# Attention with a fused feed-forward on eight cores: where the maxima are rounded and sent, where their matmuls queue, and how the products with V are spread

## The chip, the cores and the metric

The kernel runs on one Trainium2 chip, on all 8 of its cores, and each core computes one of the eight batches. The time is that of the slowest core, in device microseconds (us). The kernel before has a median of 212.14 us over three runs (211.81 to 213.5).

## What is computed

Per batch, x holds 256 channels by 512 positions (and is at once the residual, 256 rows of 512).

```
Q, K, V = x projected by Wq, Wk, Wv          # 16 heads of 16
att = Q K^T / 4 + b, masked keys at -1e30    # 512 x 512 per head
y = softmax(att) V                           # 256 x 512
gate, up = y @ Wg^T, y @ Wu^T                # 4096 each; weights are 4-bit codes
inter = gelu_tanh(gate) * up                 #   times a scale per 32
out = x + inter @ Wd^T
```

## The kernel before

Each engine has its own program, written out by hand, and they meet in semaphores. Work on numbers that need more than 16 bits is split in a high and a low half of 16 bits each.

**Attention** goes by duos: duo d holds two heads, one in each half (64 rows) of the stacks q_stack and k_stack; there are 8 duos (0 to 7), and two of them make a quad (4 heads), for which the products with V share one bank of PSUM. Softmax needs the largest score of each query first. So scores are computed twice. A *maxima tile* (`max_tile`, line 736, 8 per duo) is a matmul of 128 queries against all 512 keys into one of two banks, and VectorE reduces it to a column of `maxima` (`reduce_tile`, L596). When a duo's 8 columns are there, TensorE transposes them (`transpose_maxima`, L748), ScalarE rounds them to 16 bits (`max_high`, L445), VectorE takes the rest as low half (`max_low`, L600), and two small DMAs issued from ScalarE's queue (`move_maxima`, L452) put both into rows of q_stack. From then on the *score* matmuls of that duo (`score_half`, L760, keys by queries, into one of two pairs of banks) give the scores with the maxima already taken off, and ScalarE takes the exponential of 1,024 columns at once (`exponentials`, L462). The products with V (`product_v`, L782) take the exponentials of both duos of a quad, in 4 steps of two halves (half a product is 4 matmuls of the program, 8 records in the trace). ScalarE copies a quad's sums (`copy_av`, L468), TensorE transposes them (`transpose_y`, L797), VectorE divides (`normalise`, L607 and L610).

A duo has 4 steps k. Maxima tiles run 16 tiles, two duos, ahead of the scores, two a step, up to duo 5. Within a step TensorE executes, in order: a first score matmul S1 (upper half of the array), a first maxima tile M0, half a product or nothing, the second score matmul S0 and the second maxima tile M1, then in step 0 the transpose of the next duo's maxima, and a second half product in some steps. The table `pv_halves` gives 5 halves to an even duo and 3 to an odd one. M of tile n waits for the reduction of tile n−2; S1 waits for the exponential two steps back, and at k = 0 for the maxima's DMAs (semaphore `max_in`).

VectorE does the two reductions of a step in a row, and `max_low` behind them at k = 0. ScalarE does exponential 0, `max_high`, exponential 1, then issues the two DMAs.

SyncE's queue loads the scales of the weights pair by pair; the first loads wait until maxima of duo 2, 3, 5 and 6 have landed. GpSimd makes the first two pairs of weights, VectorE the others.

After duo 6, a mixed stretch computes duo 7 together with first pieces of the **feed-forward** part (`gate_or_up`, L868 to L870). That runs 16 pairs of tiles, TensorE without pause, to the end.

Of the kernel before, what the change touches and what calls it, by code (L numbers as in the profile page):

```python
# [26 lines left out]
DUOS = NHEAD // 2  # L27
# [37 lines left out]
def build(nc, x, mask, bias, w_qkv, packed, scales, out):  # L65
# [3 lines left out]
    with ctx:  # L69
# [191 lines left out]
        def step_tiles(d, k):  # L261

            first = TILES + AHEAD + 2 * (TT * d + k)
            return [n for n in range(first, first + 2) if n < TILES * DUOS]
# [143 lines left out]
        def _(act):  # L408
# [33 lines left out]
            def max_high(d):  # L442
                act.wait_ge(max_t, d + 1)
                wait_from(act, max_in, 32 * d)
                nc.scalar.activation(max_rows[:, 0, :], p_misc[0:TILES, 0:P], ACT.Copy,  # L445
                                     scale=-1.0 / MAX_K).then_inc(max_hi_s, 1)
# [8 lines left out]
            def exponentials(d, k):  # L455

                g, i = divmod(d, 2)
                act.wait_ge(score_mm, TT * d + k + 1)
                wait_from(act, av_done, TT * (g - 1) + k + 1)
                if d == 0 and k == 0:  # L460
                    act.wait_ge(any_set, 2)
                nc.scalar.activation(p_exp[:, k, :, i], psum[:, 2 * (k % 2):2 * (k % 2) + 2, :], ACT.Exp,  # L462
                                     scale=any_scale[:, :]).then_inc(exp_done, 1)

            def copy_av(g):
                act.wait_ge(av_done, TT * g + TT)
                wait_from(act, y_t, g)
                nc.scalar.copy(av_sb[:, :], p_av).then_inc(av_out, 1)  # L468
# [31 lines left out]
            for d in range(DUOS):  # L500
                for k in range(TT):
                    if k == AV_STEP and d % 2 == 0 and d > 0:
                        copy_av(d // 2 - 1)
                    exponentials(d, k)
                    if k == 0 and d + 1 < DUOS:
                        max_high(d + 1)
                    if k == 1 and d + 1 < DUOS:
                        move_maxima(d + 1)
            copy_av(QUADS - 1)

# [23 lines left out]
        def _(dve):  # L534
# [107 lines left out]
                    qk_low(4)  # L642
            for d in range(DUOS):
                for k in range(TT):
                    for n in step_tiles(d, k):
                        reduce_tile(n)
                    if k == 0 and d + 1 < DUOS:
                        max_low(d + 1)
                    if k == Y_STEP and d % 2 == 1 and d > 1:
                        normalise(d // 2 - 1)  # L650
                if d == DUOS - 2:
                    decode(2)
                    vector_codes(2)
# [38 lines left out]
        def _(pe):  # L692
# [72 lines left out]
            def scores(d, k):  # L765

                score_half(d, k, 1)
                score_half(d, k, 0)

            def product_v(g, k, half):  # L770
# [14 lines left out]
                if half == 1:  # L785
                    last.then_inc(av_done, 1)


            pv_halves = {(0, 0): [(-1, 1, 1), (-1, 2, 0)], (0, 1): [(-1, 2, 1)], (0, 2): [(-1, 3, 0), (-1, 3, 1)],
                         (1, 1): [(0, 0, 0)], (1, 2): [(0, 0, 1)], (1, 3): [(0, 1, 0)]}  # L790

            def transpose_y(g):
                pe.wait_ge(av_out, g + 1)
# [24 lines left out]
            for n in range(TILES + AHEAD):  # L818
# [5 lines left out]
                at = n % TT  # L824
# [10 lines left out]
            for d in range(DUOS - 1):  # L835
                for k in range(TT):
                    tiles = step_tiles(d, k)
                    halves = [(d // 2 + quad, step, half) for quad, step, half in pv_halves.get((d % 2, k), [])
                              if d // 2 + quad >= 0]
                    score_half(d, k, 1)  # L840
                    for n in tiles[0:1]:
                        max_tile(n)
                    for at in halves[0:1]:
                        product_v(*at)
                    if d < 2 and not halves:
                        nc.tensor.matmul(psum[0:1, 2 * (k % 2), :], one, one.broadcast_to([P, T]), start=True, stop=True)
                    score_half(d, k, 0)
                    for n in tiles[1:2]:
                        max_tile(n)
                    if k == 0:  # L850
                        transpose_maxima(d + 1)
                    for at in halves[1:2]:
                        product_v(*at)
                    if k == Y_STEP and d % 2 == 1 and d > 1:
                        transpose_y(d // 2 - 1)

# [33 lines left out]
            first_rows, last_rows, all_rows = slice(0, P), slice(P, C), slice(0, C)  # L890
            d, g = DUOS - 1, QUADS - 1
# [3 lines left out]
            gate_or_up(0, 0, first_rows, (0,))  # L895
            scores(d, 1)
            gate_or_up(0, 0, first_rows, (1,))
            product_v(g, 0, 0)
            product_v(g, 0, 1)
            scores(d, 2)  # L900
            transpose_y(g - 1)
            product_v(g, 1, 0)
            product_v(g, 1, 1)
            scores(d, 3)
            gate_or_up(0, 1, first_rows, (0,))
            for k in (2, 3):
                product_v(g, k, 0)
                product_v(g, k, 1)
            gate_or_up(0, 1, first_rows, (1,))
            gate_or_up(1, 0, first_rows, (0,))  # L910
            transpose_y(g)
# [78 lines left out]
```

## Time and profile before

| | us |
|---|---|
| median of 3 runs | 212.14 |
| profiled execution, its own time | 211.72 |
| span of its slowest core (core 6) | 209.9 |
| spans of the eight cores | 208.5 to 209.9 |
| TensorE busy on core 6 | 200.8 (96%) |
| VectorE busy | 161.1 (77%) |
| ScalarE busy | 110.9 (53%) |

A row of the trace's timeline gives start and duration in us, engine (PE is TensorE, PEld its weight loads, DVE VectorE, ACT ScalarE, POOL GpSimd; a q behind it, as in ACTq, is the queue that issues DMAs), line of the kernel, what is written and read, how many instructions were merged into the row (xN), and in brackets how long the engine had been idle and what ended that. Ends of matmuls are modelled, so starts are the better numbers. The granted clock of TensorE is a share of 2.4 GHz: 1.00 or, at 1.2 GHz, 0.50; a mean between them is a mix.

### The profile page before, as it was taken

To read this page: it belongs to the slowest core of one execution; us is meant where nothing else is said; L and a number is where in the kernel's file an instruction comes from. 1 tells how busy PE (TensorE), PEld (TensorE's weight loads), DVE (VectorE), ACT (ScalarE), POOL (GpSimd) and SP (SyncE) were. 2 spreads that over 40 slices of the span, in tenths; PEclk is the share of its full clock that TensorE was granted. 3 is DMA by queue.
4 is the path that set the end of the run, shared out by engine and by line. 5 is a ranking of instruction groups with operands and counts; after the bars stand their busy time and mean duration, and the time that the engine had idled before them with its cause. 6 is when DMAs were issued, how large, how long until landed. Compare 5 with 4: busy or idle time off the path is not lost.

```text
span 209.9 us, 4049 instructions; the slowest of 8 cores (208.5 to 209.9 us)
## 1 busy us (share of the span) xinstructions
PE 200.8 (96%) x1694; PEld 131.2 (63%) x1694; DVE 161.1 (77%) x213; ACT 110.9 (53%) x111; POOL 45.6 (22%) x31
## 2 busy tenths in 40 slices
PE   8999898898999999999999999999999999999993
PEld 2454242222323256988878878878878878878872
DVE  6799958888989695869889878878878878755122
ACT  3776717777776883476634742742742742711210
POOL 6530099107999922000000000000000000000000
PEclk9999959999999999999999999999999999999999
DMA  5737030364415045071854773573573563300002
GB/s 133 203 92 227 27 124 1 152 149 119 113 23 132 1 112 118 1 166 25 190 125 81 172 176 84 119 171 82 125 182 81 116 150 73 80 0 3 0 0 102
DMA packets 8262, 21.14 MB, mean 101 GB/s; under 512 B 1347, under 2 KB 5251, under 8 KB 8244
## 3 DMA queue, kind: packets, MB, share of 16 engines
q1 hardware_dynamic: 7488, 19.73, 38.8%
q0 software_dynamic: 432, 0.99, 1.4%
q8 instruction: 13, 0.21, 0.4%
q10 hardware_dynamic: 324, 0.17, 0.3%
q14 instruction: 5, 0.04, 0.1%
HBM read 17.96 MB, written 1.32 MB: 92 GB/s over the span
## 4 chain that ended last, share of the span: by engine, by line
PE 85%; DVE 5%; ACT 5%; issue 3%; ACTq 0%
PE psum L868 13%; PE psum L869 13%; PE psum L870 13%; PE psum L782 7%; PE psum L883 7%; PE psum L884 7%; PE psum L882 7%; PE psum L760 5%; PE psum L736 4%; ACT p_exp L462 3%; PE psum L717 2%; DVE maxima L596 2%; PE psum L709 2%; PE psum L811 1%; PE psum L701 1%
## 5 line engine op out<-in xcount | busy, mean ns | idle before, releaser
L868 PE MATMUL psum<-y_hi,w_ring 128*128 128x256 f16 (+1 forms) x288 | 72.1, 261 | 0.0
L870 PE MATMUL psum<-y_hi,w_ring 128*128 128x256 f16 (+1 forms) x288 | 72.0, 261 | 0.0
L869 PE MATMUL psum<-y_lo,w_ring 128*128 128x256 f16 (+1 forms) x288 | 72.0, 261 | 0.0
L585 DVE TENSOR_TENSOR w_ring<-code,scale_in 128x3072 f16<-128x3072 f16 x28 | 47.9, 1751 | 0.0
L596 DVE TENSOR_REDUCE maxima<-psum 128x1 f32<-128x512 f32 x64 | 41.6, 683 | 4.9 <-PE psum L736 4.2
L462 ACT ACTIVATE p_exp<-psum,any_scale 128x1024 f32<-128x1024 f32 x32 | 35.3, 1118 | 12.4 <-PE psum L760 12.1
L440 ACT CAST code<-code 128x3072 f16<-128x3072 fp8e4 x15 | 41.2, 2747 | 0.0
L523 ACT CAST in_hi<-inter 128x512 f16<-128x512 f32 x16 | 9.9, 618 | 42.9 <-DVE inter L666 42.9
L868 PEld LDWEIGHTS psum<-y_hi,w_ring 128*128 128x128 f16 x288 | 28.2, 98 | 3.6 <-issue 1.1
L869 PEld LDWEIGHTS psum<-y_lo,w_ring 128*128 128x128 f16 x288 | 28.2, 98 | 2.6
L870 PEld LDWEIGHTS psum<-y_hi,w_ring 128*128 128x128 f16 x288 | 28.2, 98 | 2.5
L884 PE MATMUL psum<-w_ring,in_lo 128*128 128x256 f16 (+1 forms) x96 | 29.6, 308 | 0.0
L882 PE MATMUL psum<-w_ring,in_hi 128*128 128x256 f16 (+1 forms) x96 | 29.6, 308 | 0.0
L883 PE MATMUL psum<-w_ring,in_hi 128*128 128x256 f16 (+1 forms) x96 | 29.6, 308 | 0.0
L736 PE MATMUL psum<-k_stack,q_stack 64*128 64x512 f16 x64 | 25.7, 404 | 1.6 <-DVE maxima L596 1.5
L388 POOL TENSOR_TENSOR w_ring<-code,scale_in 128x3072 f16<-128x3072 f16 x4 | 24.0, 6010 | 11.5 <-DMA scale_in<-scale_halves 11.4
L666 DVE SCALAR_TENSOR_TENSOR inter<-psum,gelu 128x512 f32<-128x512 f32 x16 | 11.0, 690 | 15.9 <-PE psum L870 10.4
L760 PE MATMUL psum<-q_stack,k_stack 64*128 64x512 f16 x64 | 20.8, 391 | 1.6 <-ACT p_exp L462 0.9
L782 PE MATMUL psum<-p_exp,v_rows 128*32 128x256 f32 x256 | 19.4, 389 | 1.4 <-ACT p_exp L462 1.4
L517 ACT ACTIVATE gelu<-psum 128x512 f32<-128x512 f32 x16 | 9.5, 596 | 19.6 <-PE psum L870 19.6
L672 DVE TENSOR_TENSOR in_lo<-inter,in_hi 128x512 f16<-128x512 f32 x16 | 11.1, 692 | 10.9 <-ACT in_hi L523 10.9
L569 DVE SCALAR_TENSOR_TENSOR code<-nibbles,code_size 128x768 uint32<-128x768 uint32 x16 | 15.7, 980 | 0.6
(83 smaller groups left out, 167.3 us busy)
## 6 DMA issues: line engine op xcount, KB each, us to landing
scale_in<-scale_halves SPq DMA_DIRECT2D x16, 768.0 KB, 6.2
nibbles<-packed SPq DMA_DIRECT2D x16, 192.0 KB, 4.6
w_ring<-scales SPq DMA_DIRECT2D x1, 768.0 KB, 5.7
scale_halves<-w_ring POOLq DMA_DIRECT2D x1, 768.0 KB, 4.5
x_in<-x SPq DMA_DIRECT2D x2, 256.0 KB, 4.4
w_proj<-w_qkv SPq DMA_DIRECT2D x1, 384.0 KB, 6.2
k_stack<-qk_parts SPq DMA_DIRECT2D x3, 128.0 KB, 2.1
q_stack<-qk_parts SPq DMA_DIRECT2D x3, 128.0 KB, 2.1
```

The costliest lines, as they stand in the source:

```text
L440: nc.scalar.copy(code_16[:, n % 2], code_8[:, n % 2].bitcast(f8)).then_inc(code_s, 1)
L462: nc.scalar.activation(p_exp[:, k, :, i], psum[:, 2 * (k % 2):2 * (k % 2) + 2, :], ACT.Exp, scale=any_scale[:, :]).then_inc(exp_done, 1)
L585: nc.vector.tensor_tensor(w_ring[:, n % RING, a], code_16[:, n % 2], scale_in[:, n % 2, a].unsqueeze(1).broadcast_to([P, 2, COLS]), ALU.mu ...
L596: nc.vector.reduce_max(maxima[:, d % 2, column:column + 1], psum[:, 4 + n % 2, :], AX.X).then_inc(max_red, 1)
L736: nc.tensor.matmul(psum[:, 4 + n % 2, :], q_stack[rows, d, t * P:(t + 1) * P], k_stack[rows, d, :], start=True, stop=True).then_inc(max_mm, 1)
L782: last = nc.tensor.matmul(p_av[r:r + 32, queries], v_rows[:, k, head_of(g, e, i), :], p_exp[:, k, e, i, queries], start=(k == 0 and half = ...
L868: nc.tensor.matmul(dst, w_hi, y_hi[:, k, rows], start=(k == 0), stop=False)
L869: nc.tensor.matmul(dst, w_hi, y_lo[:, k, rows], start=False, stop=False)
L870: last = nc.tensor.matmul(dst, w_lo, y_hi[:, k, rows], start=False, stop=(k == TT - 1))
L882: nc.tensor.matmul(dst, v_hi, w_hi, start=(p == 0 and uu == 0), stop=False)
L883: nc.tensor.matmul(dst, v_hi, w_lo, start=False, stop=False)
L884: last = nc.tensor.matmul(dst, v_lo, w_hi, start=False, stop=(p == PAIRS - 1 and uu == 1))
```

## The change

Nothing is added or taken out. ScalarE rounds the next duo's maxima ahead of the duo's first exponential and issues their DMAs right behind it, one step earlier than before. VectorE takes the low half between the step's two reductions. TensorE issues a step's maxima tiles ahead of the score matmuls, and the transpose of maxima ahead of the second maxima tile. Each duo gets four halves of products with V. In the mixed stretch scores 2 and 3 of duo 7 move ahead of products, and one piece of `gate_or_up` moves behind the last product.

```diff
# ScalarE, the loop over duos d and steps k
                     if k == AV_STEP and d % 2 == 0 and d > 0:
                         copy_av(d // 2 - 1)
+                    if k == 0 and d + 1 < DUOS:
+                        max_high(d + 1)
                     exponentials(d, k)
                     if k == 0 and d + 1 < DUOS:
-                        max_high(d + 1)
-                    if k == 1 and d + 1 < DUOS:
                         move_maxima(d + 1)
# VectorE
-                    for n in step_tiles(d, k):
+                    tiles = step_tiles(d, k)
+                    for n in tiles[0:1]:
                         reduce_tile(n)
                     if k == 0 and d + 1 < DUOS:
                         max_low(d + 1)
+                    for n in tiles[1:2]:
+                        reduce_tile(n)
# TensorE
-            pv_halves = {(0, 0): [(-1, 1, 1), (-1, 2, 0)], (0, 1): [(-1, 2, 1)], (0, 2): [(-1, 3, 0), (-1, 3, 1)],
-                         (1, 1): [(0, 0, 0)], (1, 2): [(0, 0, 1)], (1, 3): [(0, 1, 0)]}
+            between = {(0, 0): (-1, 2, 0), (0, 1): (-1, 2, 1), (0, 2): (-1, 3, 0), (1, 2): (0, 0, 1), (1, 3): (0, 1, 0)}
+            behind = {(0, 2): (-1, 3, 1), (1, 1): (0, 0, 0), (1, 3): (0, 1, 1)}
...
-                    score_half(d, k, 1)
                     for n in tiles[0:1]:
                         max_tile(n)
-                    for at in halves[0:1]:
-                        product_v(*at)
-                    if d < 2 and not halves:
+                    score_half(d, k, 1)
+                    product_part(between, d, k)
+                    if d == 0 or (d, k) == (1, 0):
                         nc.tensor.matmul(psum[0:1, 2 * (k % 2), :], one, one.broadcast_to([P, T]), start=True, stop=True)
-                    score_half(d, k, 0)
+                    if k == 0:
+                        transpose_maxima(d + 1)
                     for n in tiles[1:2]:
                         max_tile(n)
-                    if k == 0:
-                        transpose_maxima(d + 1)
-                    for at in halves[1:2]:
-                        product_v(*at)
+                    score_half(d, k, 0)
+                    product_part(behind, d, k)
                     if k == Y_STEP and d % 2 == 1 and d > 1:
                         transpose_y(d // 2 - 1)
# TensorE, duo 7 in the mixed stretch
             gate_or_up(0, 0, first_rows, (1,))
+            scores(d, 2)
             product_v(g, 0, 0)
             product_v(g, 0, 1)
-            scores(d, 2)
-            transpose_y(g - 1)
+            scores(d, 3)
             product_v(g, 1, 0)
             product_v(g, 1, 1)
-            scores(d, 3)
-            gate_or_up(0, 1, first_rows, (0,))
+            transpose_y(g - 1)
             for k in (2, 3):
                 product_v(g, k, 0)
                 product_v(g, k, 1)
+            gate_or_up(0, 1, first_rows, (0,))
             gate_or_up(0, 1, first_rows, (1,))
```

TensorE's order at the start of duo 5, before: L760 is a score matmul, L736 a maxima tile, L748 the transpose of maxima, L782 a product with V.

```order
L760 MATMUL psum<-q_stack,k_stack 128x512 [waits exp_done,max_in]
L736 MATMUL psum<-k_stack,q_stack 128x512 [waits max_red]
L760 MATMUL psum<-q_stack,k_stack 128x512
L736 MATMUL psum<-k_stack,q_stack 128x512 [waits max_red]
L748 MATMUL psum<-ident,maxima 8x128 [waits max_lo_s,y_norm,max_red]
L760 MATMUL psum<-q_stack,k_stack 128x512 [waits exp_done]
L736 MATMUL psum<-k_stack,q_stack 128x512 [waits max_red]
L782 MATMUL psum<-p_exp,v_rows 32x256 [waits v_ready,av_out,exp_done]
L782 MATMUL psum<-p_exp,v_rows 32x256 x3
L760 MATMUL psum<-q_stack,k_stack 128x512
L736 MATMUL psum<-k_stack,q_stack 128x512 [waits max_red]
```

The same place after (L763, L739, L751 and L785 are those four lines in the changed kernel):

```order
L739 MATMUL psum<-k_stack,q_stack 128x512 [waits max_red]
L763 MATMUL psum<-q_stack,k_stack 128x512 [waits exp_done,max_in]
L751 MATMUL psum<-ident,maxima 8x128 [waits max_lo_s,y_norm,max_red]
L739 MATMUL psum<-k_stack,q_stack 128x512 [waits max_red]
L763 MATMUL psum<-q_stack,k_stack 128x512
L739 MATMUL psum<-k_stack,q_stack 128x512 [waits max_red]
L763 MATMUL psum<-q_stack,k_stack 128x512 [waits exp_done]
L739 MATMUL psum<-k_stack,q_stack 128x512 [waits max_red]
L763 MATMUL psum<-q_stack,k_stack 128x512
L785 MATMUL psum<-p_exp,v_rows 32x256 [waits v_ready,av_out,exp_done]
L785 MATMUL psum<-p_exp,v_rows 32x256 x3
```

Each maxima tile now stands ahead of its score matmul, the transpose ahead of the second tile, and the product of step 1 behind both pairs instead of between them.

ScalarE's order in duo 3 and the start of duo 4, before (L445 rounds, L462 is an exponential, L452 issues a DMA of maxima):

```order
L445 ACTIVATE max_rows<-psum 8x128 [waits max_in,max_t]
L462 ACTIVATE p_exp<-psum,any_scale 128x2x512 [waits av_done,score_mm]
L452 DMA q_stack<-max_rows 2x4x128 [waits max_hi_s]
L452 DMA q_stack<-max_rows 2x4x128 [waits max_lo_s]
L462 ACTIVATE p_exp<-psum,any_scale 128x2x512 [waits av_done,score_mm] x3
```

The same after:

```order
L445 ACTIVATE max_rows<-psum 8x128 [waits max_in,max_t]
L462 ACTIVATE p_exp<-psum,any_scale 128x2x512 [waits av_done,score_mm]
L452 DMA q_stack<-max_rows 2x4x128 [waits max_hi_s]
L452 DMA q_stack<-max_rows 2x4x128 [waits max_lo_s]
L462 ACTIVATE p_exp<-psum,any_scale 128x2x512 [waits av_done,score_mm] x3
```

The rows read alike, but they are other exponentials. Before, the one between rounding and DMAs is the duo's second, and the three behind them are its third and fourth and the next duo's first. After, the one in between is the duo's first, and the three behind are its second, third and fourth.

## Rows read from the trace of the kernel before

**Rows 1.** Spans and mean granted clocks, one row a core.

```profile
core 0: 209.7 us, clock 1.000
core 6: 209.9 us, clock 0.983
```

**Rows 2.** Timeline of TensorE, core 6: start, duration, engine, line, operation.

```profile
42.02 0.39 PE L760 MATMUL psum<-q_stack,k_stack 64*128 64x512 f16 x1
...
54.83 0.39 PE L736 MATMUL psum<-k_stack,q_stack 64*128 64x512 f16 x1
...
59.88 0.39 PE L760 MATMUL psum<-q_stack,k_stack 64*128 64x512 f16 x1
...
60.20 0.64 PE L782 MATMUL psum<-p_exp,v_rows 128*32 128x256 f32 x8
...
60.78 0.39 PE L760 MATMUL psum<-q_stack,k_stack 64*128 64x512 f16 x1
...
61.01 0.38 PE L760 MATMUL psum<-q_stack,k_stack 64*128 64x512 f16 x1
...
62.87 0.27 PE L748 MATMUL psum<-ident,maxima 128*8 128x128 f32 x1
...
67.70 0.39 PE L760 MATMUL psum<-q_stack,k_stack 64*128 64x512 f16 x1
```

**Rows 3.** Timeline of ScalarE, VectorE and a weight load, core 6.

```profile
60.31 1.11 ACT L462 ACTIVATE p_exp<-psum,any_scale 128x1024 f32<-128x1024 f32 x1 [0.44 <-PE psum L760]
60.34 0.69 DVE L596 TENSOR_REDUCE maxima<-psum 128x1 f32<-128x512 f32 x1 [0.21 <-PE psum L736]
...
61.21 2.53 DVE L596 TENSOR_REDUCE maxima<-psum 128x1 f32<-128x512 f32 x4 [0.17 <-PE psum L736]
...
61.79 2.13 ACT L462 ACTIVATE p_exp<-psum,any_scale 128x1024 f32<-128x1024 f32 x2
...
62.55 0.09 PEld L736 LDWEIGHTS psum<-k_stack,q_stack 64*128 64x128 f16 x1 [0.49 <-DVE maxima L596]
...
63.79 0.25 ACT L445 ACTIVATE max_rows<-psum 8x128 f16<-8x128 f32 x1
...
64.07 0.28 DVE L600 SCALAR_TENSOR_TENSOR max_rows<-psum,max_rows 8x128 f16<-8x128 f32 x1 [0.34 <-ACT max_rows L445]
64.28 2.76 DVE L596 TENSOR_REDUCE maxima<-psum 128x1 f32<-128x512 f32 x4
```

**Rows 4.** Timeline of core 0: maxima DMAs issued in duo 1, then the scores.

```profile
38.01 1.30 ACTq L452 DMA_DIRECT2D q_stack<-max_rows  x2
...
41.46 0.09 PEld L760 LDWEIGHTS psum<-q_stack,k_stack 64*128 64x128 f16 x1 [1.09 <-DMA q_stack<-max_rows]
```

**Rows 5.** Timeline of ScalarE, rounding: core 0, then core 6, then core 4.

```profile
36.86 0.25 ACT L445 ACTIVATE max_rows<-psum 8x128 f16<-8x128 f32 x1
...
57.45 0.25 ACT L445 ACTIVATE max_rows<-psum 8x128 f16<-8x128 f32 x1
...
38.60 0.25 ACT L445 ACTIVATE max_rows<-psum 8x128 f16<-8x128 f32 x1
...
57.78 0.25 ACT L445 ACTIVATE max_rows<-psum 8x128 f16<-8x128 f32 x1
...
70.24 0.25 ACT L445 ACTIVATE max_rows<-psum 8x128 f16<-8x128 f32 x1
...
56.19 0.25 ACT L445 ACTIVATE max_rows<-psum 8x128 f16<-8x128 f32 x1
...
69.89 0.25 ACT L445 ACTIVATE max_rows<-psum 8x128 f16<-8x128 f32 x1
```

**Rows 6.** Stretches: PE PEld DVE ACT POOL busy, PEclk, DMA, GB/s; core 6, 4.

```profile
26.00:27.00 1.00, 1.00 (x7) 0.56 (x6) 0.60 (x2) 0.25 (x1) 0.66 (x1) 0.50 0.50 172
...
62.00:63.00 1.00, 0.62 (x8) 0.16 (x8) 0.66 (x3) 0.45 (x2) 1.00 (x1) 0.77 0.89 197
```

**Rows 7.** Timeline of TensorE, core 6: the last transposes of y.

```profile
83.37 0.60 PE L797 MATMUL psum<-ident,av_sb 128*128 128x128 f32 x4
```

More of the change, by code:

```diff
@@ L786, in product_v, with product_part @@
                     last.then_inc(av_done, 1)
-            pv_halves = {(0, 0): [(-1, 1, 1), (-1, 2, 0)], (0, 1): [(-1, 2, 1)], (0, 2): [(-1, 3, 0), (-1, 3, 1)],
-                         (1, 1): [(0, 0, 0)], (1, 2): [(0, 0, 1)], (1, 3): [(0, 1, 0)]}
+            between = {(0, 0): (-1, 2, 0), (0, 1): (-1, 2, 1), (0, 2): (-1, 3, 0), (1, 2): (0, 0, 1), (1, 3): (0, 1, 0)}
+            behind = {(0, 2): (-1, 3, 1), (1, 1): (0, 0, 0), (1, 3): (0, 1, 1)}
+            def product_part(table, d, k):
+                if (d % 2, k) in table:
+                    quad, step, half = table[(d % 2, k)]
+                    if d // 2 + quad >= 0:
+                        product_v(d // 2 + quad, step, half)
             def transpose_y(g):
@@ L837, in _ @@
                     tiles = step_tiles(d, k)
-                    halves = [(d // 2 + quad, step, half) for quad, step, half in pv_halves.get((d % 2, k), [])
-                              if d // 2 + quad >= 0]
-                    score_half(d, k, 1)
                     for n in tiles[0:1]:
                         max_tile(n)
-                    for at in halves[0:1]:
-                        product_v(*at)
-                    if d < 2 and not halves:
+                    score_half(d, k, 1)
+                    product_part(between, d, k)
+                    if d == 0 or (d, k) == (1, 0):
                         nc.tensor.matmul(psum[0:1, 2 * (k % 2), :], one, one.broadcast_to([P, T]), start=True, stop=True)
-                    score_half(d, k, 0)
+                    if k == 0:
+                        transpose_maxima(d + 1)
                     for n in tiles[1:2]:
                         max_tile(n)
-                    if k == 0:
-                        transpose_maxima(d + 1)
-                    for at in halves[1:2]:
-                        product_v(*at)
+                    score_half(d, k, 0)
+                    product_part(behind, d, k)
                     if k == Y_STEP and d % 2 == 1 and d > 1:
```

## The prediction

> **What bounds the kernel now.** I read the spans and clocks of all cores first. The eight cores do the same work on eight batches, and the slowest one, core 6, needs 209.9 us [rows 1]. The profiled execution counts as 211.72 us, so 1.8 us lie around the longest span, and it is 0.4 us under the median of 212.14. Then the page: TensorE is busy through the whole feed-forward part (from 83 us on), and the edit touches nothing there. A gain has to come from the attention loop, about 30 to 83 us, and it survives because TensorE starts the feed-forward part sooner.
>
> Next I read the timeline of duos 4 and 5 on core 6, engine by engine. An even and an odd duo together take 67.70 − 54.83 = 12.87 us from the last score pair of duo 3 to that of duo 5 [rows 2]. I write M for a maxima tile's matmul, S for a score matmul. These rows give every spacing that I need:
> - M and S of different halves of the array run side by side. Such a pair holds TensorE 0.32 us when a product follows (59.88 to 60.20) and 0.23 when another pair follows (60.78 to 61.01). Half a product with V takes 0.57 to 0.58 (60.20 to 60.78), the transpose of maxima 0.21 (62.87; the next matmul starts 0.21 behind it) [rows 2]. The transposes of y take 0.60 [rows 7].
> - VectorE starts a reduction every 0.61 us ((2.53 − 0.69) / 3, the four from 61.21). M to its reduction is 0.46 (59.88 to 60.34). A bank is free for the M after next 0.73 behind the start of its reduction (the second one from 61.21, 61.82, frees the M whose weights load at 62.55) [rows 3].
> - ScalarE: score to exponential 0.43 (59.88 to 60.31), exponential to the next instruction 1.01 (61.79 x2), the rounding of maxima 0.25, the low half on VectorE 0.28 behind its start (63.79, 64.07) and the next reduction 0.21 behind that (64.28) [rows 2, 3].
>
> With these spacings the old order comes out at the trace's own times (for instance maxima tile 4,2 at 59.0 and the odd duo's last pair at 12.87), so I trust them for the new order. Per two duos VectorE needs 16 × 0.61 + 2 × 0.21 + 0.6 for the normalisation = 10.8 us and TensorE about 10.2; the period of 12.87 is lost where these two wait for each other in turn.
>
> **The change, part by part.** No operation is added or removed; every one moves within a duo.
>
> *Rounding ahead of the duo's first exponential.* Before, it stood behind a 1.01 us exponential, and VectorE sat 0.34 us (duo 5) before the low half [rows 3]. Now it starts 0.31 behind the transpose (estimate: 0.27 of its row plus the 0.04 that the scores show between end and exponential). Its 0.25 us lie in ScalarE's wait for the scores, since the transpose is issued ahead of S: the exponential is not delayed.
>
> *Maxima sent behind the first exponential.* The two DMAs leave one step earlier. On core 0 they were issued at 38.01 and the next duo's score weights came at 41.46, waiting for them: 3.4 us [rows 4]. Before, by the same spacings, an even duo gave them 2.8 us (second exponential to the next duo's first score, where the exponential of step 2 frees the bank); my new timetable, below, gives 4.5 (2.42 to 6.90) and 5.3 in an odd duo. What that is worth shows between cores: from the rounding in duo 1 to that in duo 4 core 0 takes 57.45 − 36.86 = 20.59 us, core 6 57.78 − 38.60 = 19.18 [rows 5]. The 1.41 us are waits of core 0 for these transfers; core 6 escaped most of them. The Trainium skill (DMA: Bandwidth & Descriptors, the two cost components) gives a DMA a fixed cost of about 2.0 us that nothing reduces. By that figure no core would have waited and this part would be worth nothing; core 0's 3.4 us disagrees, and the row decides.
>
> *M ahead of S, transpose ahead of the second M, four products to each duo.* I replay two duos. Zero is the last pair of the odd duo.
> Even duo: product 0.32; M0 and S1 0.89; product 1.21; transpose 1.78; M1 and S0 1.99; step 1: pair 2.22, product 2.54, second pair 3.31 (waits 0.20 for VectorE, since its low half came between two reductions); step 2: 3.93, product 4.25, pair 4.82, product 5.14; step 3: pair 5.71, pair 6.01.
> Odd duo: M0 6.90, because its bank's reduction began at 6.17: a wait of 0.66 us with S1 queued behind M0. The transpose now needs the reduction from 6.78, so 7.52 instead of 7.22; second pair 7.73; step 1: 8.13, and the second pair at 9.05, waiting 0.69 for the reduction that stood behind the low half; product 9.37; step 2: 9.94, product, pair 10.83, transposes of y 11.15; step 3: 11.75, product, last pair 12.64.
> So the old wait of the first product for its exponential (0.4 us) is gone, but in its place stand waits on VectorE of 0.66, 0.30 and 0.69. The period falls from 12.87 to 12.64: 0.2 us, twice (duos 2 to 5).
> In duos 0 and 1 there are no old products to balance the load and VectorE is the whole limit; the same replay from the first scores gives the last pair of duo 1 at 41.1 against 42.02 [rows 2]: 0.9 us, mostly the two stalls of VectorE for the rounding. Ahead at the end of duo 5: 0.9 + 0.4 = 1.3 us.
>
> *Duo 7 and the mixed stretch.* Duos 6 and 7 have no maxima tiles left, scores and exponentials bound them. One product fewer is left over, and products stand where scores stood. I replay to the last transposes of y: 82.15 against 83.37 [rows 7]. Of 1.3 us 1.2 are kept. The order of the gate pieces costs nothing: TensorE works through them while ScalarE copies the last product, and three pieces instead of two cover that copy. GpSimd's weights start sooner too, since the scales' load waits for maxima landed; if that cover were missing, VectorE's codes (about 2 us) would be late, well ahead of their use.
>
> **Sum.** Core 6: 209.9 − 1.2 = 208.7. Core 0: 209.7 − 1.2 − 1.4 = 207.1. So the slowest stays core 6, and why it is slow matters: its clock was 0.50, the lower of the two levels (1.2 GHz), from 26 to 32 us [rows 6], ahead of anything the edit moves. 208.7 + 1.8 = 210.5 us. If no core suffers that in an execution, 207.2 + 1.8 = 209.0.
>
> **Rivals.**
> *A, as summed, one core with the low stretch: 210.5.* For it: the stretch lies in untouched code.
> *B, no core has it: 209.0.* Seven of eight cores did not; then all the transfers' waits count. Against it: with eight cores one hit is enough.
> *C, slower: the clock falls in the odd duos.* TensorE has a sparse stretch at the end of each even duo, and there core 4 fell to 0.50 (0.77 in the microsecond from 62) [rows 6]. That cost it 1.24 us: rounding to rounding, duos 4 to 6, is 69.89 − 56.19 = 13.70 against 12.46 on core 6 [rows 5]. The new order makes this stretch sparser: 1.65 us of waiting between 6.2 and 9.1, against about 0.8 before. If it falls in all three odd duos on the slowest core, 210.5 + 3.7 = 214.2; the time is above the old one from two falls on. Against it: before, one of 24 such stretches fell. The Trainium skill (TensorE: Matmul & The Clock Gate, HAM oscillation) warns of just this: a loop whose matmuls pause for others each round is throttled again and again.
> *D, the moved M costs what the rounding gives.* S now stands behind a wait for VectorE. If a reduction's bank is free 0.1 us later than in my spacings, each of 28 steps could lose up to 0.1, but only in the some 10 steps that wait: 1 us, and 211.5. Nothing in the rows supports the later release.
> *E, the DMAs go no earlier in effect.* If the low half is late, the second issue stands in front of the second exponential; it then lands 0.3 us later, still inside 4.5. Time as A.
>
> **How the numbers follow.** A (with E) 0.48, B 0.22, D 0.14, C 0.16, of which 0.08 lies above the range's top. Predicted is A, 210.5. The range must reach B (209.0, less 0.3 for a slowest core other than core 0) and the start of C with two falls (210.5 + 2.5 = 213.0): 208.7 to 213.0. About 1% (2.1 us) is what a measurement of this kernel can tell from no change. Faster by more (under 210.0): B and a good third of A, 0.40. Slower by more (over 214.3): 0.07. Within 1%: 0.53.
>
> **What would show it.** In the changed profile: VectorE's idle time before the low half under 0.4 us in each duo, and the rounding starting before the exponential of its duo; the DMA wait before a duo's first scores gone on all cores; two waits of 0.6 to 0.7 us of maxima matmuls for reductions in each odd duo; two duos in 12.6 us; the last transposes of y 1.2 us sooner on a core with the low stretch and some 2.5 sooner on the others; the slowest core the one with a low clock. The prediction is wrong if the transposed maxima come later than 0.4 us behind the transpose, if the clock falls in more than one odd duo, or if transfers still hold the scores at 4.5 us.

## The result and the profile after

The changed kernel is slower: 213.52 us (median of 20 runs, 212.9 to 214.53) against 212.24 before (20 runs), a ratio of 1.0057 with a 95% interval of 1.0042 to 1.0072. The forecast was 210.5 us in a range of 208.7 to 213.0, and "faster": the sign is wrong and the time lies above the range. Every ratio and every count of cores below leaves out the executions in which the chip's slower state shows, while the medians keep them. The profiled execution took 212.9 us, its slowest core 211.1.

The spans and mean granted clocks of all cores of the changed kernel, which answer to [rows 1]:

```profile
core 0: 210.4 us, clock 0.984
core 1: 206.7 us, clock 1.000
core 2: 210.4 us, clock 0.976
core 3: 210.2 us, clock 0.976
core 4: 211.1 us, clock 0.976
core 5: 210.0 us, clock 0.980
core 6: 210.4 us, clock 0.975
core 7: 209.8 us, clock 0.974
```

Core 1 is what the prediction worked out: it kept its clock and is 1.8 us faster than it was (208.5). The other seven did not keep it. That is no chance of one execution. Over 19 executions of the changed kernel, 13 of 152 cores have a mean clock of 0.995 or more; over 53 executions of the kernel before, 313 of 424 have. Cores at full clock (0.999 or more) take 206.9 us after (median of 13) and 208.6 before (median of 196). The reordering makes a core 1.7 us faster and takes the clock from nearly every core, and the time is that of the slowest.

Where does the clock fall? Stretches of 1 us on core 0 of the changed kernel (busy us of PE, PEld, DVE, ACT and POOL, then granted clock, DMA share, GB/s):

```profile
46.00:47.00 1.00, 0.39 (x1) 0.09 (x1) 1.00 (x3) 1.00 (x2) 0.00 (x0) 1.00 0.71 141
47.00:48.00 1.00, 0.00 (x0) 0.00 (x0) 0.27 (x1) 0.08 (x1) 0.06 (x1) 0.69 0.00 0
48.00:49.00 1.00, 0.70 (x2) 0.18 (x2) 0.00 (x0) 0.00 (x0) 1.00 (x1) 0.50 0.00 0
...
53.00:54.00 1.00, 1.00 (x10) 0.10 (x2) 0.41 (x1) 0.00 (x0) 0.93 (x1) 0.50 0.00 0
54.00:55.00 1.00, 1.00 (x8) 0.51 (x6) 0.73 (x2) 0.70 (x1) 0.99 (x1) 0.90 0.00 0
```

TensorE did nothing from 46.5 to 48.3, and the clock went to the lower level within that gap and stayed there until 54. What it waited for stands in the timeline of the same core:

```profile
40.93 7.89 SPq L282 DMA_DIRECT2D scale_in<-scale_halves  x2
...
41.66 1.07 ACTq L452 DMA_DIRECT2D q_stack<-max_rows  x2
...
47.95 5.98 POOL L388 TENSOR_TENSOR w_ring<-code,scale_in 128x3072 f16<-128x3072 f16 x1 [10.02 <-DMA scale_in<-scale_halves]
...
48.29 0.10 PEld L763 LDWEIGHTS psum<-q_stack,k_stack 64*128 64x128 f16 x1 [2.12 <-DMA q_stack<-max_rows]
48.30 0.60 PE L763 MATMUL psum<-q_stack,k_stack 64*128 64x512 f16 x1 [1.83 <-DMA q_stack<-max_rows]
```

The row of SyncE's queue joins two issues. The first load is issued at 40.93; the 7.89 us run to the end of the second load's issue, which waits for duo 3's maxima, and are not the time of the load. GpSimd waits for the first load and starts at 47.95, so that load took 7.0 us.

Duo 3's maxima were issued at 41.66, 0.7 us behind the first 768 KB load of scales, and landed at 48.3, 6.6 us later and 0.3 us behind the load. Compare [rows 4], 3.4 us. So the transfer did leave one step earlier and yet landed no sooner, because that step put it right behind the load's start: on core 6 of the kernel before it was issued at 45.9, when the load had run 4 us, and duo 3's scores began at 49.1.

```profile
41.92 7.67 SPq L282 DMA_DIRECT2D scale_in<-scale_halves  x2
...
45.89 1.07 ACTq L452 DMA_DIRECT2D q_stack<-max_rows  x2
...
48.74 6.00 POOL L388 TENSOR_TENSOR w_ring<-code,scale_in 128x3072 f16<-128x3072 f16 x1 [11.40 <-DMA scale_in<-scale_halves]
...
49.06 0.09 PEld L760 LDWEIGHTS psum<-q_stack,k_stack 64*128 64x128 f16 x1 [0.75 <-DMA q_stack<-max_rows]
```

(Timeline of core 6 before.) In both kernels the maxima land 7.1 to 7.4 us behind the start of the load on these cores, whenever they were issued. On all 16 cores of the two profiles they land within 0.6 us of the moment at which GpSimd has the load.

The wait as such is not new. In the kernel before all eight cores wait for duo 3's maxima, 0.4 to 1.7 us on the weight load, and none falls there. Core 0, which waits longest, kept 1.000:

```profile
48.94 0.09 PEld L760 LDWEIGHTS psum<-q_stack,k_stack 64*128 64x128 f16 x1 [1.67 <-DMA q_stack<-max_rows]
```

Nor was the 3.4 us of [rows 4] a transfer without company. Timelines of the kernel before, core 0 and then core 6:

```profile
37.59 0.61 POOL L379 DMA_DIRECT2D scale_halves<-w_ring  x1 [0.30 <-POOL w_ring L377]
...
36.73 0.61 POOL L379 DMA_DIRECT2D scale_halves<-w_ring  x1 [0.30 <-POOL w_ring L377]
...
39.76 1.07 ACTq L452 DMA_DIRECT2D q_stack<-max_rows  x2
```

GpSimd stores 768 KB of scales. On core 0 the store was issued 0.4 us ahead of duo 2's maxima (38.01), and they took 3.4 us; on six more cores the gap is the same and they took 3.4 to 3.7. On core 6 the store was 3.0 us ahead, and the load that waits for these maxima was issued at 41.92, 2.2 us behind them.

In the profile after, cores 0, 1 and 5 waited for duo 3's maxima (2.1, 0.9 and 1.0 us on the weight load). Core 0 fell within that wait. Core 5 fell at 48.0, 1.4 us behind its own, and was at 0.50 until 55; core 1 kept its clock. The other five did not wait for the transfer, because a fall at 25 to 27 us had made them late. Cores 2, 3 and 4 fell for 3 to 4 us from 50 on, behind the thinned start of duo 3, and had been at 0.50 already from 26 to 33 us. Cores 6 and 7 were at 0.50 from 25 or 26 to 35 or 36 and had no later fall. The slowest, core 4, has an early fall and this one:

```profile
50.00:51.00 1.00, 0.50 (x4) 0.11 (x2) 1.00 (x3) 0.92 (x1) 1.00 (x1) 0.83 0.78 215
51.00:52.00 1.00, 1.00 (x10) 0.20 (x8) 0.90 (x2) 0.64 (x1) 1.00 (x1) 0.50 1.07 307
```

What the order itself does is seen on core 1. The end of duo 4 and the start of duo 5, timeline of TensorE (L739 maxima tile, L763 score, L751 transpose of maxima):

```profile
57.84 0.39 PE L739 MATMUL psum<-k_stack,q_stack 64*128 64x512 f16 x1
57.84 0.39 PE L763 MATMUL psum<-q_stack,k_stack 64*128 64x512 f16 x1
58.73 0.39 PE L739 MATMUL psum<-k_stack,q_stack 64*128 64x512 f16 x1 [0.50 <-DVE maxima L596]
58.83 0.37 PE L763 MATMUL psum<-q_stack,k_stack 64*128 64x512 f16 x1
59.32 0.27 PE L751 MATMUL psum<-ident,maxima 128*8 128x128 f32 x1
59.53 0.39 PE L739 MATMUL psum<-k_stack,q_stack 64*128 64x512 f16 x1
...
59.97 0.39 PE L739 MATMUL psum<-k_stack,q_stack 64*128 64x512 f16 x1
...
60.87 0.39 PE L739 MATMUL psum<-k_stack,q_stack 64*128 64x512 f16 x1 [0.51 <-DVE maxima L596]
```

From the last pair of duo 4 the replay gave 0.89, 1.51, 1.72, 2.12 and 3.04 us to these five places (6.90, 7.52, 7.73, 8.13 and 9.05 less 6.01); the rows give 0.89, 1.48, 1.69, 2.13 and 3.03. Two duos, by the rounding in duos 4 and 6 of core 1, take 66.54 − 53.94 = 12.60; 12.64 was forecast.

```profile
53.94 0.27 ACT L445 ACTIVATE max_rows<-psum 8x128 f16<-8x128 f32 x1 [0.52 <-PE psum L751]
...
66.54 0.27 ACT L445 ACTIVATE max_rows<-psum 8x128 f16<-8x128 f32 x1 [0.52 <-PE psum L751]
```

### The profile page after: what moved, and what is told of

It reads as the page before. It is cut to its first block, busy times and chain, and to the rows that moved or that the text cites. A ratio compares the mean times of both kernels' runs of the same rounds, so it can differ in the third digit from the quotient of the medians.

```text
span 211.1 us, 4049 instructions; the slowest of 8 cores (206.7 to 211.1 us)
## 1 busy us (share of the span) xinstructions
PE 200.1 (95%) x1694; PEld 130.6 (62%) x1694; DVE 161.5 (76%) x213; ACT 111.5 (53%) x111; POOL 45.9 (22%) x31
## 4 chain that ended last, share of the span: by engine, by line
PE 81%; DVE 8%; DMA 4%; ACT 2%; issue 1%; POOL 1%; SPq 0%; ACTq 0%
PE psum L874 13%; PE psum L876 13%; PE psum L875 13%; PE psum L785 8%; PE psum L739 7%; PE psum L890 7%; PE psum L888 7%; PE psum L889 7%; DVE maxima L596 6%; DMA x_in<-x 3%; PE psum L712 2%; DMA k_stack<-seed_rows 2%; PE psum L763 1%; PE psum L720 1%; PE psum L807 1%
## 5 line engine op out<-in xcount | busy, mean ns | idle before, releaser
L462 ACT ACTIVATE p_exp<-psum,any_scale 128x1024 f32<-128x1024 f32 x32 | 35.3, 1118 | 8.2 <-PE psum L763 7.4
L739 PE MATMUL psum<-k_stack,q_stack 64*128 64x512 f16 x64 | 25.6, 414 | 4.9 <-DVE maxima L596 4.6
L763 PE MATMUL psum<-q_stack,k_stack 64*128 64x512 f16 x64 | 22.8, 406 | 1.0 <-ACT p_exp L462 1.0
L739 PEld LDWEIGHTS psum<-k_stack,q_stack 64*128 64x128 f16 x64 | 6.0, 94 | 23.1 <-DVE maxima L596 15.8
L785 PE MATMUL psum<-p_exp,v_rows 128*32 128x256 f32 x256 | 20.3, 404 | 0.0
```

Source lines behind the costliest of these rows:

```text
L739: nc.tensor.matmul(psum[:, 4 + n % 2, :], q_stack[rows, d, t * P:(t + 1) * P], k_stack[rows, d, :], start=True, stop=True).then_inc(max_mm, 1)
L785: last = nc.tensor.matmul(p_av[r:r + 32, queries], v_rows[:, k, head_of(g, e, i), :], p_exp[:, k, e, i, queries], start=(k == 0 and half = ...
```

## The experiments

Three causes could make the changed kernel slow: **the transfer** (duo 3's maxima behind the load), **the clock** (TensorE's pauses bring it down, whatever makes them), and **the order** (maxima tiles ahead of scores). Each was taken away alone and together. All ratios are against the kernel before on the same chip, and its time differs: 213.33 us beside e1 to e4, 212.22 beside e5 to e8, 212.50 beside e9 to e12. Between these groups only the ratios compare.

| run | edit | us | ratio, 95% interval | executions behind it | cores at 0.995 or more |
|---|---|---|---|---|---|
| before | | 212.24 | 1 | | 313 of 424 |
| after | | 213.52 | 1.0057 (1.0042 to 1.0072) | 19 of 20 | 13 of 152 |
| e1 | after, filler in the duos | 213.30 | 1.0014 (0.9978 to 1.0050) | 6 of 6 | 11 of 48 |
| e2 | after, scores first | 215.32 | 1.0098 (1.0052 to 1.0145) | 6 of 6 | 0 of 48 |
| e3 | before, new table of products | 213.14 | 0.9994 (0.9956 to 1.0031) | 5 of 7 | 30 of 40 |
| e4 | before, rounding and sending moved | 214.68 | 1.0072 (1.0035 to 1.0108) | 6 of 6 | 3 of 48 |
| e5 | after, sending late again | 213.94 | 1.0063 (1.0039 to 1.0087) | 9 of 12 | 8 of 72 |
| e6 | after, loads later | 211.65 | 0.9957 (0.9930 to 0.9985) | 10 of 12 | 34 of 80 |
| e7 | after, loads later, filler in the duos | 210.50 | 0.9910 (0.9881 to 0.9938) | 6 of 6 | 44 of 48 |
| e8 | e7 and filler ahead of the duos | 209.55 | 0.9869 (0.9842 to 0.9896) | 6 of 6 | 48 of 48 |
| e9 | before, both fillers | 212.26 | 0.9991 (0.9969 to 1.0014) | 12 of 12 | 91 of 96 |
| e10 | before, loads later | 216.49 | 1.0126 (1.0070 to 1.0182) | 3 of 6 | 17 of 24 |
| e11 | before, both fillers, loads later | 217.53 | 0.9998 (0.9962 to 1.0034) | 2 of 12 | 16 of 16 |
| e12 | e8, scores first | 209.57 | 0.9870 (0.9845 to 0.9895) | 4 of 4 | 32 of 32 |

The count of cores of the kernel before is over the 53 executions beside the experiments. e10 and e11 rest on few of their executions; the others took longer, and so the medians lie far from the ratios.

**Which part of the change does it: e2, e3, e4.**

```diff
# e3, the kernel before
-            pv_halves = {(0, 0): [(-1, 1, 1), (-1, 2, 0)], (0, 1): [(-1, 2, 1)], (0, 2): [(-1, 3, 0), (-1, 3, 1)],
-                         (1, 1): [(0, 0, 0)], (1, 2): [(0, 0, 1)], (1, 3): [(0, 1, 0)]}
+            pv_halves = {(0, 0): [(-1, 2, 0)], (0, 1): [(-1, 2, 1)], (0, 2): [(-1, 3, 0), (-1, 3, 1)],
+                         (1, 1): [(0, 0, 0)], (1, 2): [(0, 0, 1)], (1, 3): [(0, 1, 0), (0, 1, 1)]}
```

> The kernel before with only the table of products changed: four halves in each duo. Clock theory: the half that leaves step 0 of the even duos is missing nowhere else, the odd duo's stretch without a product is unchanged, so the clock is as before: 212.0 to 212.8 us. Rival (the table alone thins the stretch): 213 us or more, with clocks of 0.50 behind 44 us on half of the cores.

```diff
# e4, the kernel before: ScalarE's and VectorE's part of the change, and
+                    if k == 0:
+                        transpose_maxima(d + 1)
                     score_half(d, k, 0)
                     for n in tiles[1:2]:
                         max_tile(n)
-                    if k == 0:
-                        transpose_maxima(d + 1)
```

> The kernel before with only rounding, low half, sending and transpose moved; scores ahead of maxima tiles and the table of products as before. Replay theory: VectorE's stalls before the low half go, cores at full clock gain 1 to 2 us, and if the clock holds the time is 210.5 to 211.5 us. Clock theory in its strong form (any gain of VectorE's opens waits in TensorE that bring the clock down): 212.5 to 213.5 us with falls behind 44 us on most cores.

```diff
# e2, the changed kernel
-                    for n in tiles[0:1]:
-                        max_tile(n)
                     score_half(d, k, 1)
+                    for n in tiles[0:1]:
+                        max_tile(n)
...
-                    for n in tiles[1:2]:
-                        max_tile(n)
                     score_half(d, k, 0)
+                    for n in tiles[1:2]:
+                        max_tile(n)
```

> The changed kernel with each score matmul issued ahead of its maxima tile again (rounding, sending, place of the transpose and table of products as changed). Clock theory: the waits before maxima tiles now have score matmuls ahead of them, but as many matmuls lie in the same stretch, so clocks fall nearly as often: 213 to 214 us. Rival (maxima tiles ahead of scores are what hurts): the time falls to 211 to 212 us and the falls behind 44 us go too.

The table is innocent (0.9994, and 30 of 40 cores keep their clock, like before). Rounding and sending early, with the low half and the transpose that go with it, does the harm alone: e4 is at 1.0072 with 3 of 48 cores at 0.995 or more. In its profile the wait for the maxima at duo 3 is 1.8 to 2.9 us on seven cores. Weight load of the first score of duo 3, core 0 of e4:

```profile
48.73 0.10 PEld L763 LDWEIGHTS psum<-q_stack,k_stack 64*128 64x128 f16 x1 [2.89 <-DMA q_stack<-max_rows]
```

e2 missed both ranges: with scores first the kernel is no faster, so the order of scores and maxima tiles is not what hurts. Its ratio is 1.0098 against 1.0057 for the changed kernel, with intervals that overlap, so that it is slower than the changed kernel is not shown. The wait at duo 3 is 2.5 to 3.8 us on the seven cores that have it (core 1, which fell early and came late, waits 0.7), against 0.9 to 2.1 on three cores after. My reading, which no run tries by itself: a maxima tile ahead of the score that waits still feeds VectorE, one behind it does not.

**Transfer or clock: e1, e5, e6, e7, e8.**

```diff
# e1, the changed kernel: one matmul by a constant, result unread
-                    if d == 0 or (d, k) == (1, 0):
+                    if d == 0 or (d % 2, k) in ((1, 0), (1, 1), (0, 3)):
```

> The changed kernel with one matmul by a constant, whose result nobody reads, between the two score matmuls of steps 0 and 1 of every odd duo and step 3 of every even duo. Clock theory: the changed kernel is slower because TensorE's granted clock falls to 0.50 in the thinned stretches between 44 and 62 us (six of its eight cores). The filler costs about 0.3 us where TensorE waited 0.3 to 0.7 us anyway, so few or no cores fall behind 44 us, and the time is 211 to 212 us, under the changed kernel's 213.5 and at or under before (212.2). Falls at 25 to 32 us stay. Rival (the waits for reductions and for the maxima's transfer cost the time, not the clock): no gain, 213.5 to 214.5.

```diff
# e5, the changed kernel
-                    if k == 0 and d + 1 < DUOS:
+                    if k == 1 and d + 1 < DUOS:
                         move_maxima(d + 1)
```

> The changed kernel with the maxima's two DMAs issued behind the duo's second exponential again, all else as changed. Collision theory: duo 3's maxima then are issued 2.3 us behind the load's start instead of 1, and still land when it ends, so duo 3 waits as long; duo 2's and 4's waits return (as before, 0.7 to 1.2 us each on most cores), and the time is 213.5 to 215. Rival (sending early is what hurts): the falls between 46 and 54 become as rare as before and the time is 211.5 to 212.5 us.

```diff
# e6, the changed kernel, SyncE's queue
             sp.wait_ge(scale_out, 16)
-            maxima_landed(2)
+            maxima_landed(3)
             load_scales(0)
-            maxima_landed(3)
-            load_scales(1)
             maxima_landed(4)
+            load_scales(1)
```

> The changed kernel with the first two loads of scales (768 KB each) started one gate later: the first when duo 3's maxima have landed, the second when duo 4's have. In the changed kernel duo 3's maxima are issued within 1 us of the first load's start and land only when it ends, 5.5 to 7.7 us later. Collision theory: duo 3's maxima now land in about 2.2 us, the waits of 0.9 to 2.1 us before duo 3's scores are gone, and with them most of the falls of the clock that begin at 46 to 50 us; those at 52 and the early ones (25 us) stay where they were by chance. Slowest core 209.0 to 210.5, time 211 to 212.3 us. Rival (the clock falls of the reordering by itself, no matter the transfer): the same time as the changed kernel, 213 to 214 us, with falls on most cores between 46 and 54.

> The loads one gate later, as in the run beside it, and also the constant matmul in steps 0 and 1 of odd duos and step 3 of even duos. If collision and thinness of the odd duos' start both bring the clock down, this has the fewest falls behind 44 us and gives 210 to 211.5 us; if the collision alone does, it equals the run beside it plus up to 0.5 us of the filler's own time.

```diff
# e8, on top of e7 (loads later, filler in the duos)
                 if 2 * TT <= n < 3 * TT or n == TILES + AHEAD - 1:
-                    nc.tensor.matmul(psum[0:1, 0, :], one, one.broadcast_to([P, T]), start=True, stop=True)
+                    for _ in range(2 if n < 3 * TT else 1):
+                        nc.tensor.matmul(psum[0:1, 0, :], one, one.broadcast_to([P, T]), start=True, stop=True)
```

> The loads one gate later with the fillers in the duos, and one more constant matmul behind each of maxima tiles 8 to 11, where the early falls (25 to 32 us, five of eight cores in the changed kernel's profile, one of eight before) begin. Clock theory: the early falls go too, nearly all cores stay at 1.00, and the slowest core takes 207.5 to 208.5 us: 209.5 to 210.5 us. Rival (early falls do not hang on that stretch): as the run without them, 210 to 212 us.

e1 missed its range. By the ratios (1.0014 against 1.0057) the filler alone brings about 0.9 us, and since the intervals overlap even that is not certain; 11 of 48 cores keep their clock. (Its expectation counts six cores of the changed kernel with a fall behind 44 us; there are five.) In its profile no core has an early fall, all eight wait 1.2 to 2.9 us for duo 3's maxima, and six of them fall at 48 to 51 us. Filler beside the wait does not fill the wait. e5, on the other hand, shows that sending one step earlier is not what hurts either: sent late, with everything else as changed, duo 3's maxima still come with the end of the load (waits of 1.1 to 2.2 us on six cores) and the ratio is 1.0063. Duo 2's and 4's waits, which I expected back, did not return. What hurts is that VectorE and TensorE now reach duo 3 earlier while the load ends when it did, and that goes back to the earlier rounding: on cores without an early fall the wait is 1.2 to 2.9 us in e1, 1.8 to 2.9 in e4, and was 0.4 to 1.7 before.

e6 settles the transfer. The load starts behind duo 3's maxima, and no core waits for maxima any more. Core 1 of e6:

```profile
41.18 1.09 ACTq L451 DMA_DIRECT2D q_stack<-max_rows  x2
...
43.39 6.62 SPq L282 DMA_DIRECT2D scale_in<-scale_halves  x2
```

The load, which waits for their landing, starts 43.39 − 41.18 = 2.2 us behind their issue: that is the transfer's time with nothing beside it. The time is 211.65, ratio 0.9957, as expected; but in the profile four cores still fall, at 48 to 49 or at 60 to 63 us, in the odd duos' thin starts, and 34 of 80 keep their clock. So the transfer is one cause and the thin stretch another. e7 adds the filler there: 44 of 48 cores stay up, 210.50 us. e8 also fills the stretch ahead of the duos, where the early falls begin in code that the change left alone: 48 of 48, 209.55 us, 1.3% under before. The cores at full clock tell the two causes apart: their median is 206.9 us in the changed kernel, 206.3 in e6, 206.4 in e7 and 206.5 in e8. The transfer costs such a core 0.6 us; the fillers make no core faster, and what they bring from e6 to e8 is the clock. Spans and clocks of e8:

```profile
core 0: 205.9 us, clock 1.000
core 1: 206.7 us, clock 1.000
...
core 6: 207.4 us, clock 1.000
core 7: 205.4 us, clock 0.999
```

**Is it the reordering or the helpers: e9, e10, e11, e12.** e9 to e11 put the helpers of e8 on the kernel before (with the duos' filler in steps 0 of odd and 3 of even duos), e12 is e8 with e2's edit.

```diff
# e9 and e11, the kernel before
-                    if d < 2 and not halves:
+                    if (d < 2 and not halves) or (d % 2, k) in ((1, 0), (0, 3)):
```

> The kernel before with the constant matmul in step 0 of odd duos and step 3 of even duos and a second one behind maxima tiles 8 to 11, nothing else changed. If the clock costs the old order little (three quarters of its cores are at full clock anyway) and its slowest core at full clock takes 209 to 210 us for the transfers' waits, the fillers bring 0 to 0.7 us: 211.5 to 212.2. Rival (the fillers alone are the gain of the last batch, whatever the order): 210 us or less.

> The kernel before with the first two scale loads one gate later. Duo 3's maxima now are issued with no load in flight, duo 4's inside the first load, which starts at 47 instead of 41 us; the old order has only 2.8 us for them, so the wait moves from duo 3 to duo 4, and GpSimd's weights end 6 us later, around 80 us, where VectorE's decoding waits for the shared port: 211.5 to 213.5 us. Rival (the load's place alone is the gain): 210.5 us or less.

> The kernel before with both: fillers and the loads one gate later. It is the fair partner of the version that won the last batch (209.55 us, ratio 0.987). Theory: the reordering itself is worth about 2 us at full clock, so this takes 211 to 213 us. Rival (the reordering is worth nothing): 209.5 to 210.

> The winner of the last batch (reordered, loads one gate later, both fillers) with each score matmul ahead of its maxima tile again. With clock and transfer out of the way it measures that part alone. If maxima tiles ahead of scores keep VectorE fed, this is 0.5 to 1.5 us slower than 209.55; if they only trade one wait for another, as in the working of the prediction, it is within 0.5 us of it.

e9: with 91 of 96 cores at full clock the old order stays at 0.9991. Full clock on all cores is worth little to it, since a core at full clock takes 209.2 us (median of 59) with its waits for transfers. Without the fillers it takes 208.6 (median of 75 on the same chip), so part of what the clock gives goes to the fillers. e10 is worse than expected, 1.0126. Nobody waits for duo 3's maxima any more, but on core 0 duo 5's (issued at 57.56) now come behind the second pair's load (issued at 53.8) and two loads of packed weights:

```profile
61.77 0.09 PEld L759 LDWEIGHTS psum<-q_stack,k_stack 64*128 64x128 f16 x1 [1.79 <-DMA q_stack<-max_rows]
```

e11's ratio of 0.9998 rests on two of its twelve executions, and its median is 217.53. The profile, of one of the other ten, shows four cores at 215 to 216 us, each with a wait of 3.1 to 4.5 us before a later duo. Core 0:

```profile
65.20 1.07 ACTq L451 DMA_DIRECT2D q_stack<-max_rows  x2
...
65.52 14.62 SPq L282 DMA_DIRECT2D scale_in<-scale_halves  x2
...
72.15 0.09 PEld L759 LDWEIGHTS psum<-q_stack,k_stack 64*128 64x128 f16 x1 [4.11 <-DMA q_stack<-max_rows]
```

The first of duo 6's two transfers was issued 0.3 us ahead of the third pair's load and the second behind it, and the maxima landed 7.0 us after the first. So with the loads later the old order runs into the same collision elsewhere. How much of the ten executions' time is this wait was not tried.

The reordering at full clock is read from cores with full clock. With the loads later they take 209.5 us in e11 (15 cores) and 209.0 in e10 (16), against 206.3 in e6 (34) and 206.5 in e8 (45): some 3 us. As it was given it is about 1.7. e12 equals e8 (0.9870 and 0.9869, each to 0.0025): with clock and transfer out of the way, maxima tiles ahead of scores bring nothing and cost nothing, to about 0.5 us. The table brought nothing on the old order (e3). That leaves the earlier rounding as what works, and in e4 the three cores at full clock take 207.5 us, against 208.95 before on that chip. The moves in duo 7 were not run by themselves.

## Why the prediction was wrong

- **What bounds it, and the spacings: right.** The replay met the changed order on core 1 to 0.03 us a step and 0.04 us in 12.6. The forecast of core 1 by the same steps as core 0's, its 208.5 less about 2.4, would have been 206.1; it took 206.7, and the wait for duo 3's maxima (0.65 us on its matmul) is what is missing. On core 1 the last transposes of y start at 80.21 us instead of 82.08, 1.9 us sooner, where some 2.5 were forecast.
- **Rounding ahead of the first exponential: right in its mechanism.** On core 1 the rounding starts 0.31 us behind the transpose (59.32, 59.63), as estimated, the low half 0.30 behind that and the exponential at 59.99. VectorE's idle time before the low half, forecast under 0.4 in each duo, is 0.3 in duo 2 and duo 4; in duo 3 it is 0.8 and in duo 6, which has no maxima tiles, 1.25.
- **Maxima sent behind the first exponential: the first step that failed.** "In my new timetable it gives 4.5" is right as a timetable, and the landing of 3.4 us from [rows 4] was taken for what a transfer takes. It is not a property of the transfer. Duo 3's takes 2.2 us alone (e6) and 6.6 behind the load (core 0 after). The prediction moved the transfer without asking what it would now stand behind. On core 0 the load's start hardly moves (40.93 us instead of 41.48), while duo 3's maxima are issued at 41.66 instead of 44.85, and so right behind it. The row itself held a warning: its 3.4 us had GpSimd's store for company, and core 6 of the same trace took 2.2. Rival E, "still inside 4.5", fell with it. The Trainium skill (DMA: Bandwidth & Descriptors, the two cost components) gives about 2.0 us as the roughly constant part of a DMA. The prediction put that aside by the row; it is close to the 2.2 us of e6 for a transfer without company, and the rows with company show 3.4 to 7.0.
- **Maxima tiles ahead of scores and the table of products: sized right, attributed wrong.** Core 1's rows give 0.66 and 0.67 us for the first and the last of the three waits (0.89 and 0.90 between the pairs, less the 0.23 that a pair holds). But e12 shows that the order of tiles and scores does not matter at full clock, and e3 that the table alone does nothing to the old order.
- **The sum: failed at "the slowest stays core 6, and why it is slow matters".** It took the clock of every other core as given, with seven cores free of the early fall. In the profile after three were, and one of them had no fall at all. The mechanism that decided is rival C, and its bare condition was stated (a thinner stretch); its chance was put at 0.16 with half of that above the range, on the ground that one of 24 stretches had fallen before. That count spoke of the old order. By the prediction's own replay the stretch got 1.65 us of waits where it had 0.8, and on cores 0, 1 and 5 a pause of 0.9 to 2.1 us for a transfer came on top. C's price was also low: 1.24 us a fall was forecast. From the rounding in duo 3 to that in duo 4 core 1 takes 6.90 us and core 4, with its fall of 3.4 us, 57.80 − 49.45 = 8.35, so 1.45 more. Core 0, whose fall lasted 6.8 us, takes 57.74 − 49.24 = 8.50 there, 1.6 more, and the wait ahead of it adds 7.94 − 6.45 = 1.49.
- **Early falls (they begin at 25 to 27 us): one slow core was assumed, five came.** One core had such a fall in the profile before and five in the profile after, in code that is the same; the experiments' profiles have none to two of eight. So five is probably the chance of that execution, but cores 6 and 7, which fell nowhere else, still took 210.4 and 209.8 us: in this one profile the early falls alone would have used up the gain. How often they came in the other executions is not known. e8 shows that they can be had away too, for about 1 us (210.50 to 209.55).

## What to carry to other kernels

When a small transfer is issued earlier, look up what large one will be in flight at its new place, and put the large one behind it rather than ahead: its landing was then 2.2 us instead of 5.5 to 6.6. Look again at every later place where the two meet, for moving the load helped the new order (e6) and hurt the old one (e10). Where several cores run one program and the slowest counts, a reordering that saves time on a core and thins TensorE's work can lose it all through the clock; look at how dense TensorE is in every stretch that the change makes to wait, and lay a matmul without a reader into the waits that are left. A gain worked out at full clock is a forecast for that clock alone.

## What the runs showed that I had not expected

- Two 2 KB transfers issued within 1 us behind a 768 KB load landed with the load, 5.5 to 6.6 us later on cores 1 and 0 of the changed kernel, and with such a load issued between the two of them they took 7.0 us (e11, core 0); issued with nothing in flight they took 2.2 us.
- In e6 the clock went to 0.50 at the start of duo 3 on cores 0, 5 and 6, where no wait of TensorE's from 43 us to the fall was longer than 0.51 us, and constant matmuls in these stretches kept it up (e7). The Trainium skill (TensorE: Matmul & The Clock Gate, HAM oscillation) describes a loop whose pauses throttle it again and again. Its pauses are waits for DMAs, far longer than these; here it was one or two falls a core, each some 1.5 us, and enough for the sign.
- The old order takes longer for the same work at full clock (208.6 us against 206.9) and still keeps its clock on three cores of four. So the sum of TensorE's waits does not tell where the clock falls. That their spread does is my guess: core 0 of the kernel before kept its clock through a wait of 1.67 us. Why the clock fell on one core and not on its neighbour with the same timetable was not tried, and stays open.
